# Scores from parts, norm steps in another order, and the second network's counts turned during its propagation

## The diff under test

Scores of the first network are made of three products, high·high, high·low and low·high, of queries and keys. Their parts are made by ScalarE (high) and VectorE (difference) during the value rows, and for two chunks of queries during attention. The parts lie where the transposed input lay, so the attention's output goes to another place. In the norms that run beside a projection, the transposed parts of the fourth tile are made one turn earlier, and one low part of a weight moves to a later stage. In the second network the counts and x are loaded during the last block's projections, the degree factors go to the rows of V (before) and to the copies out (after the product), so that the counts themselves are used as they are; each count tile is turned between two groups of the first propagation and copied out by VectorE. The rows of the norm between the convolutions are made, as far as their statistics allow, during the first convolution. The low and high parts of the third network's value weights are made in its projection stage.

```diff
@@ PE attention: scores @@
+                        (qh, ql), (kh, kl) = [q[h][:, i * P:(i + 1) * P] for q in QUERIES], [k[h] for k in KEYS]
+                        hv = halves(n % 2)
+                        for a, w in ((0, 2), (2, 2), (4, 1)):
+                            cols = slice(a * 250, (a + w) * 250)
+                            pe.matmul(hv[:, a:a + w, :], qh, kh[:, cols], start=True, stop=False)
+                            pe.matmul(hv[:, a:a + w, :], qh, kl[:, cols], start=False, stop=False)
+                            o = pe.matmul(hv[:, a:a + w, :], ql, kh[:, cols], start=False, stop=True)
+                        o.then_inc(S["s_done"], 1)
+                        return
...
@@ VectorE and ScalarE: the parts @@
+            def key_parts(t, j):
+                a, n = CHUNKS[j]
+                for c in range(KC):
+                    wait(v, S["k_hi"], t("k_hi"), KC * j + c + 1)
+                    v.tensor_tensor(KEYS[1][c][:, a:a + n], T3[:, c, a:a + n], KEYS[0][c][:, a:a + n].bitcast(F32), ALU.subtract).then_inc(S["k_parts"], 1)
...
+                turned_out(t, a + n)
+                for c in range(KC):
+                    act.activation(KEYS[0][c][:, a:a + n], T3[:, c, a:a + n], ACT.Copy).then_inc(S["k_hi"], 1)
...
@@ VectorE, norm beside a projection @@
-                    if in_parts and d >= 2:
+                    if in_parts and d >= 2 and (alone or d != LEAD):
                         low_T(t, d - 2)
+                    if in_parts and not alone and d == LEAD - 1:
+                        low_T(t, d - 1)
...
@@ second network, VectorE @@
-            for i in range(NT):
-                v.wait_ge(S[f"dense_in{i // 2}"], 32)
-                v.wait_ge(S["ct_done"], i + 1)
-                v.scalar_tensor_tensor(DENSE[:, i, :], DENSE[:, i, :], DINV[:, i:i + 1], DINVB, ALU.mult, ALU.mult).then_inc(S["dense_ready"], 1)
-            take_groups(at("prop1"), T2, KC)
-            update(at("conv1"), V, add=False)
-            norm(at("mid1"), V, "affine", dst=V, slope=0.01)
+            take_scaled(at("prop1"), counts=True)
+            first_conv(at("conv1"), at("mid1"))
...
+            def take_scaled(t, counts=False):
+                g = 0
+                for j, (a, n) in enumerate(CHUNKS):
+                    for m in range(KC):
+                        wait(v, S["grp_done"], t("grp_done"), g + 1)
+                        v.tensor_tensor(T2[:, m, a:a + n], bank((g + 2) % 3, 128, n), DINVB[:, a:a + n], ALU.mult).then_inc(S["out_d"], 1)
+                        if counts and g < NT:
+                            turned_counts(g)
+                        g += 1
...
@@ second network, PE @@
-            for i in range(NT):
-                pe.wait_ge(S[f"dense_in{i // 2}"], 32)
...
-                for j in range(NT):
-                    o = pe.transpose(hv[:, j // 2, (j % 2) * P:(j % 2 + 1) * P], DENSE[:, i, j * P:(j + 1) * P], IDENT[0:P, 0:P])
-                o.then_inc(S["ct_done"], 1)
-                columns_of(at("pre1"), i, V, "xn_ready")
+            def propagate_counts(t, t_norm, first):
...
+                        for s_ in range(NT):
...
+                            o = pe.matmul(bank((g + 2) % 3, 128, n), V[:, s_, m * 128:(m + 1) * 128], CN[s_][:, a:a + n], start=(s_ == 0), stop=(s_ == NT - 1))
...
+                        if first and g < NT:
+                            turn_counts(g)
+                            columns_of(t_norm, g, None, "xn_ready")
...
+                    for c in {5: [0, 1], 6: [2], 7: [3], 9: [4, 5]}.get(i, []):
+                        columns_of(t_norm, c, None, "y_ready")
```

More of the change, by code:

```diff
@@ L89, in build @@
         H8 = view(aT2, 128, 2 * KC, N)
-        DENSE = view(aT3, P, NT, N)
+        CN = [view(aW + i * N if i < 6 else aT1 + (i - 6) * N, P, N) for i in range(NT)]
+        COUNT_PARTS = [(0, 3, view(aW, P, 3, N)), (3, 6, view(aW + 3 * N, P, 3, N)), (6, NT, view(aT1, P, 4, N))]
+        XR = view(aP + 2 * KC * D, P, 6, D)
+        W1 = [view(aP + k * KC * D, 128, KC * D) for k in (0, 1, 2, 0)]
         LC = view(aLC, P, 2, N)
@@ L95, in build @@
         BIA = [view(aLC, P, N, BH), view(aR, P, N, BH)]
-        CTS = [view(aW + (2 + k) * KC * D, P, N) for k in range(2)]
+        CTS = [view(aW + 6 * N, P, N), view(aP + 3 * KC * D, P, N)]
         CTD = [view(aP + i * N if i < 6 else aW + 2 * KC * D + (i - 6) * N, P, N) for i in range(NT)]
@@ L125, in build @@
         T2P = [[part(f"T2_{which}_{c}", a + c * N, N) for c in range(KC)] for which, a in (("high", aT2), ("low", aT3))]
+        QUERIES = [[part(f"Q_high_{c}", aT1 + c * N, N) for c in range(KC)], T2P[0]]
+        KEYS = [[part(f"K_high_{c}", aW + 2 * KC * D + c * N, N) for c in range(KC)], T2P[1]]
+        OUT_T = [T1P[0], by_chunk(part("out_low", aT2, KC * N))]
         class Weight:
@@ L435, in _ @@
                 load(xs_rows[i], X[:, i, :], "x_saved")
+            load(WV.raw, A["w2"][2], "w2_in")
             sp.wait_ge(S["gb_used"], 1)
+            for k in range(2):
+                sp.wait_ge(S[f"ct_saved{k}"], 32 * NT // 2)
             load(CWR, A["later_rows"][0], "cwr_in")
@@ L614, in row @@
                         wait(v, S["yT_ready"], t("yT_ready"), i - 1)
+                    if i >= 2 and slope is not None:
+                        wait(v, S["vs_ready"], t("vs_ready"), i - 1)
                     if kind == "cond":
@@ L646, in wait_gate, with last_update @@
                 v.wait_ge(S["gate"], gates[0])
+            def last_update(t, norm_at):
+                for i in range(NT):
+                    if i == NT - 1:
+                        scaled(norm_at, 1)
+                    wait(v, S[f"res_in{i // 6}"], t(f"res_in{i // 6}"), 32)
+                    step(v.tensor_tensor(X[:, i, :], X[:, i, :], XR[:, i, :] if i < 6 else V[:, i, :], ALU.add))
+                    wait(v, S["upd_done"], t("upd_done"), i + 1)
+                    v.tensor_tensor(X[:, i, :], X[:, i, :], bank(i % 4), ALU.add).then_inc(S["x_upd"], 1)
+                    if i:
+                        wait(v, S["x_upd"], t("x_upd"), i)
+                        o = v.bn_stats(BN[:, i - 1, :], X[:, i - 1, :])
+                    if i in (4, 8):
+                        step(o)
+                        statistics(norm_at, i // 4 - 1, *BATCHES[i // 4 - 1])
+                    if i == 5:
+                        scaled(norm_at, 0)
+                wait(v, S["x_upd"], t("x_upd"), NT)
+                step(v.bn_stats(BN[:, NT - 1, :], X[:, NT - 1, :]))
+                statistics(norm_at, 2, *BATCHES[2])
+                scaled(norm_at, 2)
@@ new lines, in first_conv @@
+            def first_conv(t, t_norm):
+                row = norm_turns(t_norm, "affine", slope=0.01, in_parts=False)
+                for i in range(NT):
+                    wait(v, S["upd_done"], t("upd_done"), i + 1)
+                    v.tensor_copy(V[:, i, :], bank(i % 4)).then_inc(S["x_upd"], 1)
+                    wait(v, S["x_upd"], t("x_upd"), i + 1)
+                    o = v.bn_stats(BN[:, i, :], V[:, i, :])
+                    if i in (3, 7):
+                        step(o)
+                        statistics(t_norm, i // 4, *BATCHES[i // 4])
+                        scales(t_norm, i // 4, *BATCHES[i // 4])
+                    for d in {3: [0, 1], 4: [2], 5: [3], 7: [4, 5]}.get(i, []):
+                        row(d)
+                step(o)
+                statistics(t_norm, 2, *BATCHES[2])
+                row(6)
+                row(7)
+                scales(t_norm, 2, *BATCHES[2])
+                row(8)
+                row(9)
@@ L659, in update @@
                     o.then_inc(S["x_upd"], 1)
+                    if turn is not None and i == NT - 1:
+                        turn(i - LEAD)
                     if i:
@@ L677, in update, with qkv @@
                     statistics(norm_at, 2, *BATCHES[2])
-            def qkv(t, scale, turn, cwr_at, values=False, counts=None, merges=()):
+            def qkv(t, scale, turn, cwr_at, values=False, counts=None, merges=(), split_keys=False):
                 wait(v, S["col_in"], t("col_in"), 16)
@@ L708, in qkv @@
                         v.tensor_copy(V[:, i, :], bank(g % 4)).then_inc(S["out_d"], 1)
+                    if split_keys and i == 5:
+                        key_parts(t, 0)
+                        query_parts(t, 0)
+                    if split_keys and i == 7:
+                        key_parts(t, 1)
                     g += 1
+                if split_keys:
+                    key_parts(t, 2)
                 if counts is not None:
@@ L781, in merge, with attention @@
                     v.tensor_tensor(MRG[:, 4, :], MRG[:, 1, :], MRG[:, 3, :], ALU.add).then_inc(S["mrg_ready"], 1)
-            def attention(t, heads, third, counts=False, merges=()):
+            def attention(t, heads, third, counts=False, merges=(), split_at=None):
                 steps = heads * NT
@@ L1015, in _ @@
                 if last:
```

(122 more changed lines are left out.)

170 lines of the change are left out of this document (94 added, 76 removed).

## What the kernel has to compute

```python
h = relu(layernorm(x)); x = x + net0(h)   # 4 blocks, 4 heads of 128
h = relu(layernorm(x)); x = x + net1(h)   # two Chebyshev convolutions
h = relu(layernorm(x)); x = x + net2(h)   # attention with 8 heads of 64
h = relu(layernorm(x)); x = x + net3(h)

# net0, each block
y = cond_layer_norm(x, cond); q, k, v = y @ wq + bq, y @ wk + bk, y @ wv + bv
scores = einsum('ehd,ehd->eh', q[src], k[dst])      # softmax over the edges of src
x = x + segment_sum(attn * v[dst], src) @ wo + bo
x = x + relu(cond_layer_norm(x, cond) @ m_w1 + m_b1) @ m_w2 + m_b2

# net1
norm = -dinv[src] * dinv[dst]
def conv(x, W0, W1, b):
    return x @ W0 + segment_sum(x[src] * norm, dst) @ W1 + b
h = conv(h, W1_0, W1_1, b1)
h = leaky_relu(layer_norm(h) * gamma + beta, 0.01)
out = conv(h, W2_0, W2_1, b2)
```

## Baseline

| what | value |
|---|---|
| median of 3 runs | 3446.47 us (3446.31 to 3448.39) |
| profiled execution | 3433.51 us, span 3431.7 us |
| TensorE busy | 3013.6 us (88%) |
| VectorE, ScalarE busy | 1625.7 us (47%), 1057.4 us (31%) |
| TensorE on the chain that ended last | 72% of the span |
| scores, L1451 | 552.2 us busy (first and third network) |
| L1398 idle before | 53.6 us, released by VectorE at L569 (`T_low`) |
| L1588 turns of counts, wait for ScalarE L1086 | 29.3 us, 9 times |
| TensorE busy from 1000 to 1100 us | 100.00 us, granted clock 1.00 |
| L805 maximum; L1248 exponential | 1782 ns; 1336 ns each |

### One profiled run, no edit

How to read it: one execution, slowest core, us unless ns; L and a number is a source line. 1 busy time by engine, 2 the same in 40 slices (tenths; PEclk the granted TensorE clock), 3 DMA queues, 4 the chain that set the end, 5 groups by cost and what they waited for, 6 DMA issues and landing times.

```text
span 3431.7 us, 40183 instructions
## 1 busy us (share of the span) xinstructions
PE 3013.6 (88%) x16396; PEld 2283.7 (67%) x16396; DVE 1625.7 (47%) x3073; ACT 1057.4 (31%) x1478; POOL 780.4 (23%) x532
## 2 busy tenths in 40 slices
PE   3878359989999889998899998698979899999998
PEld 3776248867788677887678876453537677776644
DVE  7895036555355563545635455103042555555422
ACT  0013036542354332443415433201121333333300
POOL 4888820012244220442203431100000000000000
PEclk9999779999999999999999999799989899999999
DMA  7432289631111110111101113600112554342030
GB/s 221 73 57 25 19 205 324 219 109 34 26 32 25 38 46 26 32 25 38 46 18 32 32 27 72 167 0 0 45 33 53 124 118 110 89 95 78 15 105 30
DMA packets 127249, 245.73 MB, mean 72 GB/s; under 512 B 81768, under 2 KB 83993, under 8 KB 121340
## 3 DMA queue, kind: packets, MB, share of 16 engines
q1 hardware_dynamic: 29341, 152.36, 16.1%
q0 software_dynamic: 91648, 64.84, 9.8%
q10 hardware_dynamic: 6078, 25.97, 2.1%
HBM read 160.81 MB, written 87.59 MB: 72 GB/s over the span
## 4 chain that ended last, share of the span: by engine, by line
PE 72%; DVE 10%; POOL 7%; issue 5%; DMA 3%; ACT 2%; POOLq 0%; SPq 0%; DVEq 0%; ACTq 0%
PE banks L1451 15%; PE banks L1468 13%; PE banks L1458 7%; PE banks L1389 7%; PE banks L1530 6%; POOL cnt_odd L516 4%; PE banks L1398 4%; PE banks L1399 3%; PE banks L1400 3%; PE banks L1408 3%; POOL cnt_tab L516 3%; PE banks L1409 3%; PE banks L1410 3%; DVE arena L805 2%; DMA ct_tab<-arena 1%
## 5 line engine op out<-in xcount | busy, mean ns | idle before, releaser
L1451 PE MATMUL banks<-arena 128*125 128x500 f32 (+3 forms) x1440 | 552.2, 519 | 18.7 <-ACT arena L1244 4.4
L1468 PE MATMUL banks<-arena 125*125 125x128 f32 (+1 forms) x4800 | 558.9, 272 | 0.0
L1468 PEld LDWEIGHTS banks<-arena 125*125 125x125 f32 x4800 | 543.0, 188 | 0.0
L805 DVE CUSTOM_DVE_ANT_0 arena<-banks,arena 125x1250 f32<-125x1250 f32 x240 | 427.6, 1782 | 9.3 <-issue 9.3
L1451 PEld LDWEIGHTS banks<-arena 128*125 128x125 f32 (+1 forms) x1440 | 250.6, 187 | 256.4 <-issue 249.7
L541 POOL DMA_INDIRECT bia_tab<-arena x160 | 198.6, 1241 | 922.7 <-DVE arena L781 880.0
L1458 PE MATMUL banks<-arena 125*125 125x125 f32 x2400 | 312.2, 278 | 101.9 <-ACT arena L1248 101.6
L1244 ACT ACTIVATE arena<-banks 125x750 f32<-125x750 f32 x240 | 191.0, 796 | 651.0 <-PE banks L1458 648.2
L1458 PEld LDWEIGHTS banks<-arena 125*125 125x125 f32 x2400 | 292.5, 190 | 133.3 <-ACT arena L1248 104.8
L1248 ACT ACTIVATE arena<-arena 125x1250 f32<-125x1250 f32 x240 | 320.7, 1336 | 88.9 <-DVE arena L808 88.5
L804 DVE MEMSET arena<- 125x1 f32 x240 | 14.2, 59 | 564.1 <-PE banks L1451 494.9
(11 more groups left out here) (225 smaller groups left out, 4363.5 us busy)
## 6 DMA issues: line engine op xcount, KB each, us to landing
bia_tab<-arena POOLq DMA_DIRECT2D x9, 5000.0 KB, 68.7
arena<-bia_tab SPq DMA_DIRECT2D x9, 4375.0 KB
arena<-in_w SPq DMA_DIRECT2D x32, 1024.0 KB, 5.3
arena<-lc_tab SPq DMA_DIRECT2D x30, 546.9 KB
arena<-key_dram SPq DMA_DIRECT2D x19, 500.0 KB, 4.3
cnt_tab<-arena ACTq DMA_DIRECT2D x1, 6187.5 KB, 28.8
cnt_odd<-arena ACTq DMA_DIRECT2D x1, 6187.5 KB, 44.4
cnt_tab<-cnt_odd POOLq DMA_DIRECT2D x10, 610.4 KB, 8.9
```

The costliest lines, as they stand in the source:

```text
L805: v.tensor_tensor_reduce(out=pairs(PR[:, n % 2, :]), in0=halves(n % 2), in1=add, scale=1.0, scalar=-3.0e38, op0=ALU.add, op1=ALU.max, accu ...
L1451: o = pe.matmul(hv[:, a:a + w, :], q, k[:, a * 250:(a + w) * 250], start=True, stop=True)
L1468: o = pe.matmul(bank(6 + i % 2)[:, h * dh:(h + 1) * dh], PT[:, n % 2, j * P:(j + 1) * P], V[:, j, h * dh:(h + 1) * dh], start=(j == 0), st ...
```

## Expected

It took TensorE to bound the first network's attention and the second network's propagation. Terms: 61 (scores) - 6 (copies) + 44 (counts) + 14 (norm between convolutions) + 12 (norm order) = 125 us less, so 3322 us, range 3280 to 3362.

## Timing with the edit

Faster: a run takes 4.5% less time than it did.

The kernel takes 3291.04 us (median of 4, 3286.42 to 3299.68) against 3447.43 us before (4 runs): a ratio of 0.9547, 95% interval 0.9525 to 0.957, or 156 us less. The two profiled executions have spans of 3284.7 and 3431.7 us, 147.0 us apart, and it is this difference that the traces divide.

A forecast was written before the change was run, and what follows sets the result against it.

The forecast's parts named there:

- Scores by parts, 0.38 us a step: First network's attention: nine overlapping products of parts take 1.7 us instead of 2.10; over 160 steps 61 us less.
- What the parts cost, 6 us: Splitting keys and queries: copies mostly beside the value rows, only the last keys exposed, some 1.5 us a layer.
- The norms' order, 12 us: Reordered norm steps shorten the next projection's wait, 53.6 us in all, by perhaps 12 us.
- Counts turned inside the propagation: Second network's start: propagation some 6 us after the last update row, 60 us less; turns inside give 16 us back.
- The norm between the convolutions, 14 us: Second network: rows of this norm started during the convolution, about 14 us less.
- The strongest way to a slower kernel: Attention's products of parts don't overlap: 3.2 us a step, 176 us more in all, 3558 us; chance of slower 0.02.

## Looking back

### Why the prediction was right, and where its steps missed

**The outcome.** It said faster, 3322 us, 3280 to 3362; the kernel takes 3291 us. The sign and range hold, but the sum was 125 us where 156 were measured and 147.0 us lie between the two profiled spans. The kernel is faster because TensorE no longer stands waiting where one stage hands over to the next, and does less work for the scores. In the traces the gain has three parts: 68.2 us from the last down projection to the second convolution of the second network (363.1 to 294.9 us), 50.0 us from the order of the norms' last steps (45.8 us in the first network and 4.2 us in the third), and 36.1 us from the first network's attention; -7.3 us are spread over the rest. The prediction had 58, 12 and 55. That the total fell into the range is in part luck, as two misses worked against each other: the norms brought 38 us more than it had, the attention 19 us less. Had the attention brought its 55 us beside the norms' 50, the kernel would have taken some 3272 us, below the range. Undoing parts of the change one at a time confirms the three: turning the counts ahead of the propagation cost 36.5 us (3327.55), loading them late 27.3 us (3318.37), the old order of the norms 48.2 us (3339.25), and single f32 scores 44.5 us (3335.54), 38.7 us of it in the first network's attention. The 13.8 us that the norm between the convolutions brought, part of the 68.2, were not tested by a run of their own.

**Scores by parts, 0.38 us a step.** Right. The prediction took the distance between starts, not the durations, and got 1.7 us for nine products (its own terms, six at 0.23 and three at 0.12 us, add up to 1.74); they take 1.71 us, and a step 4.99 us for 5.38. Durations of 0.39 and 0.28 us still stand in the records after. This is also why the slower kernel that it named did not come about.

**What the parts cost, 6 us.** Mis-sized. 160 steps at 0.39 us are 62 us, and 36.1 us remain, so 26 us are lost. Part of it is at the entry of each attention, on ScalarE, which the prediction had only copying beside the value rows. Its timeline after, block 1:

```profile
888.00 1.32 ACT L1321 ACTIVATE K_high<-arena 128x250 fp32r<-128x250 f32 x4 [2.47 <-PE banks L1601]
889.23 3.35 ACT L1328 ACTIVATE Q_high<-arena 128x500 fp32r<-128x500 f32 x8
892.59 1.28 ACT L1441 ACT_TABLE_LOAD   x1
893.89 1.34 ACT L1441 ACTIVATE arena<-arena 125x1250 f32<-125x1250 f32 x1
```

and before:

```profile
901.92 1.28 ACT L1248 ACT_TABLE_LOAD   x1
909.20 1.34 ACT L1248 ACTIVATE arena<-arena 125x1250 f32<-125x1250 f32 x1 [6.00 <-DVE arena L808]
```

Before, the table for the exponential was loaded during the value rows and ScalarE then waited 6.00 us. Now eight copies of queries that are needed only from the fifth and ninth tile on, 3.35 us, and the table load stand ahead of the first exponential. The first turn comes 6.17 us after the first scores instead of 5.55, and the next is 5.43 us away instead of 4.44. With scores that are 0.39 us shorter, two of them ahead of the first turn and one ahead of the next, 4.77 and 4.05 us were due, so by this estimate 2.8 of the 3.7 us that block 1 loses are lost there. No run moved these copies, so that they are the cause is read from the rows and not shown by an experiment. The Trainium skill, "ScalarE: Activation LUTs", What ACT_TABLE_LOAD costs, gives about 1283 ns for the load; the rows here say 1.28 us. Block 0 lost most: it gained 3.8 us of 15.6. One step takes 9.26 us there: ScalarE idles 5.61 us until a store of the log counts has landed (22.52 us for that one), and TensorE idles 2.86 us behind it. With only the fourth tile's parts made later, the same attention took 299.1 us instead of 308.7 and has no such step, so this loss depends on how the transfers fall, and what else sets it stays open.

**The norms' order, 12 us.** Right in kind and mis-sized fourfold. The prediction looked only at the 53.6 us of wait and guessed a part of it. The next projection's first group needs the transposed parts of four tiles, and the fourth came one turn too late: TensorE idled 5.7 us and now 1.5, at eight handoffs, 34 us; over all such projections its idle time fell from 53.6 to 23.0 us. With only those parts made later again, the kernel took 3329.7 us, 0.9697 of the kernel before, and 3.5 to 3.9 of the 4.3 us came back at each down projection. The term that was missing is the clock. Behind 5.7 us of idle time the first eight to twelve products started 0.42 us apart, and behind 1.5 us 0.23 us apart, in stretches with a mean granted clock of 0.80 and 1.00; 0.42 us is the pace of the lower level, 1.2 GHz, and 0.23 us that of 2.4 GHz. The first twelve products took 4.67 to 5.14 us at the seven handoffs of the first network and now take 2.80, some 14.5 us in all. In the third network they still take 4.35 us for 4.49: behind 1.76 us of idle time the clock fell there again. So 34 us of waits and 14.5 us of clock make up nearly all of the 50.0 us. Some of the clock's share is lost again: in the up projections of blocks 0 and 1 the products ran at half pace behind a later wait of 2.36 us, where before, and in blocks 2 and 3 after, they kept the full pace. With idle products put into the old wait of the kernel before, the first query and key projection behind such a handoff went from 63.25 to 61.05 us, which is what the change makes of it (61.05 us). The effect is shown there; as a saving over the whole kernel it is not, since that kernel took 3434.68 us, a ratio of 0.9987 (0.9966 to 1.0008). The Trainium skill, "TensorE: Matmul & The Clock Gate", Part 1, says that the lower clock is the default state and that activity releases it; these rows agree, as the products at 0.42 us go over to 0.23 us while TensorE works.

**Counts turned inside the propagation.** Right within a few us. The start of the propagation was put 6 us behind the last update row, and it follows it with none, because its first group needs the last row tiles only at its end and they are made while it runs: 67.5 us gained for 60. The turns inside cost 13.1 us for 16. In the kernel before, four stores of turned tiles took 40.6 of the 58.1 us from the first turned tile to the propagation. Both halves of the edit are needed: turning all tiles first brings back 38.5 us, since the turns run at 2.48 us instead of 1.09 on a TensorE that waits (mean granted clock 0.57 there), and each store of a turned tile (6 to 10 us) holds one of two buffers; loading the counts only after the last update row brings back 29.9 us. Behind groups of 8.39 us the stores are all hidden.

**The norm between the convolutions, 14 us.** Right in size: the stretch from the first convolution to the second took 178.8 us and now takes 164.9, 13.8 us less. From the end of the first convolution to the second group of the second propagation it was 27.9 us and is 16.0. No run undid this part alone, so the cause is read from the traces.

**The strongest way to a slower kernel.** Products that cost their full durations would have given 3558 us. They overlap: the nine take 1.71 us, and a step 4.99 us.

### What to carry to other kernels

Read the pace of a matmul from the distance between starts, and price a wait of TensorE with what stands behind it: here 4.2 us less of waiting brought another 2.1 us at the same place, at seven of eight handoffs, because the clock no longer fell. A shorter wait does not promise that: at the eighth, 1.76 us of idle time were still followed by the lower clock. When a group waits for n tiles, look at the order of the last one's steps on the vector engines first; moving one copy and one subtraction a turn earlier in each of eight norms was worth 42.1 us in their stretches, more than the 36.1 us that were left of replacing 160 scores. Work that is said to be beside a bound engine has to be checked at the borders of its stage: copies that are needed sixteen steps later stood ahead of the first exponential.

### What the runs showed beyond that

The third network's attention is the same code in all kernels and took 492.4 us before, 498.4 after, and 503.4, 503.5, 508.2, 508.4, 508.5 and 510.1 us in the others. Most of the difference lies in its first steps. TensorE idles 12 us there until the first exponential, and then runs at a granted clock of 0.50, though it is busy throughout: for less than a full step more in the kernel before, for one in the kernel after, for two or three in the others. From the kernel with the norms' old order (stretch, its length, busy time of PE, PEld, DVE, ACT and POOL, granted clock, DMA share, GB/s):

```profile
2572.00:2583.00 11.00, 11.00 (x37) 8.19 (x36) 3.23 (x5) 2.11 (x3) 0.00 (x0) 0.50 0.54 95
2583.00:2594.00 11.00, 11.00 (x38) 8.23 (x37) 3.25 (x5) 2.11 (x3) 0.00 (x0) 0.50 0.01 1
2594.00:2605.00 11.00, 11.00 (x38) 8.24 (x37) 3.25 (x5) 2.11 (x3) 0.00 (x0) 0.50 0.00 0
2605.00:2612.00 7.00, 7.00 (x36) 5.87 (x36) 3.24 (x5) 2.11 (x3) 0.00 (x0) 0.77 0.00 0
```

A step takes 10.95 us there instead of 5.88. The first ten steps take 62.3 us before, 67.5 after and 72.6 to 79.5 in the others. Two kernels, the one with all tiles turned first and the one with late counts, lose 5.1 us more behind the last step, where the last products run at half pace too. Up to 18 us go this way from kernel to kernel, as much as some of the effects studied here, which is why the stages are compared by their own durations. What decides it was not tried.
